# Batch loops written out as straight programs in a transformer layer kernel

## What was changed

The helper that ran a body for all batches becomes a plain Python loop, which writes out the body for all 8 batches. `b` is then a number and not a register, so each address and each wait value is a constant. The transfer queue's loop is written out in the same way. The helper `wait_apart` was a wait followed by an increment of a semaphore that nobody reads; the increment and the semaphore go. The operations of each engine, their order and their waits stay.

```diff
         def batches(eng, body):
-            with eng.Fori(0, NB - 1) as b:
+            for b in range(NB):
                 for c in range(NC):
-                    body(b, c, True)
-            for c in range(NC):
-                body(NB - 1, c, False)
+                    body(b, c, b < NB - 1)
...
         def wait_apart(eng, counter, value):
             eng.wait_ge(counter, value)
-            eng.sem_inc(waits_apart, 1)
...
-        waits_apart = sem("waits_apart")
...
-            with sp.Fori(0, NB - 2) as b:
-                batch(b, True)
-            batch(NB - 2, False)
-            batch(NB - 1, False)
+            for b in range(NB):
+                batch(b, b < NB - 2)
```

## What the kernel has to compute

```python
# tokenizer
out = jnp.einsum('bnd,ed->bne', patches, W) + b + pos
h = jnp.concatenate([h, txt], axis=1)                   # (8, 1101, 256)
# attention, on _layernorm(h)
q = src @ Wq.T + bq;  k = src @ Wk.T + bk;  v = src @ Wv.T + bv
scores = jnp.einsum('bid,bjd->bij', q, k) * scale       # masked where q or k of feature 0 is 0
out = jnp.einsum('bij,bjd->bid', softmax(scores), v) @ Wo.T + bo
# experts, on _layernorm(h); routing from the mean over the tokens of each batch
h = gelu(jnp.einsum('nd,edf->enf', xf, W1) + b1)        # 256 -> 512
y = jnp.einsum('enf,efd->end', h, W2) + b2              # 512 -> 256
out = _layer_norm(weighted sum of the top 2 + x, gamma, beta)
# both parts are added to h
```

## Baseline

| what | before |
|---|---|
| median of 3 runs | 1221.49 us (1220.01 to 1224.14) |
| profiled execution, its time | 1223.77 us |
| its span in the trace | 1222.0 us |
| mean granted TensorE clock | 0.965 |
| TensorE matmul busy | 1152.4 us, 94% |
| VectorE busy | 931.6 us, 76% |
| ScalarE busy | 567.7 us, 46% |
| GpSimd busy | 460.5 us, 38% |
| instruction queues q14 and q8 | 55 packets, 0.45 MB; 17 packets, 0.28 MB |

### One profiled run, no edit

One profiled execution on the slowest core, in us unless ns is written; L12 is line 12 of the kernel. 1 busy time (PEld: TensorE's weight loads), 2 busy tenths in 40 slices (PEclk: granted clock), 3 DMA queues, 4 the chain that ended last, 5 costly groups with the idle time before them and its releaser, 6 DMA issues.

```text
span 1222.0 us, 27760 instructions
## 1 busy us (share of the span) xinstructions
PE 1152.4 (94%) x8062; PEld 1113.5 (91%) x8062; DVE 931.6 (76%) x2390; ACT 567.7 (46%) x1174; POOL 460.5 (38%) x937
## 2 busy tenths in 40 slices
PE   7789999999999999999999998499999999999998
PEld 6679989999989999899899998499999999999998
DVE  4758878878778787788788754568788888878885
ACT  2333434433434333334343432476666656667652
POOL 3313434433333434333344333334344344424432
PEclk9689989999999999999999999699999999999999
DMA  5000000000000000000000000412130303113000
GB/s 153 1 1 1 2 1 0 0 1 0 0 1 0 1 1 1 1 1 0 1 0 0 1 1 1 151 27 85 35 97 26 93 21 101 56 59 101 26 21 29
DMA packets 38843, 33.59 MB, mean 27 GB/s; under 512 B 12195, under 2 KB 34419, under 8 KB 38771
## 3 DMA queue, kind: packets, MB, share of 16 engines
q1 hardware_dynamic: 38771, 32.86, 8.7%
HBM read 23.83 MB, written 9.02 MB: 27 GB/s over the span
## 4 chain that ended last, share of the span: by engine, by line
PE 59%; DVE 20%; issue 10%; ACT 5%; DVEq 2%; POOL 1%; DMA 1%; SPq 1%; ACTq 0%; POOLq 0%
PE ps L1192 22%; PE ps L1263 18%; PE ps L1406 11%; PE ps L1132 5%; DVE xn L800 3%; DVE yb L1030 2%; PE ps L1197 2%; ACT gel L693 2%; ACT PT_hi L618 1%; DVE h_lo L1006 1%; DVE PT_lo L926 1%; DVE zs L885 1%; DVE st L888 1%; POOL x2s L521 1%; DVE yb L1025 1%
## 5 line engine op out<-in xcount | busy, mean ns | idle before, releaser
L1263 PE MATMUL ps<-V_hi,PT_hi 128*128 (+5 forms) x648 | 189.1, 292 | 0.0
L1263 PE MATMUL ps<-V_lo,PT_hi 128*128 (+5 forms) x648 | 186.8, 288 | 0.0
L1263 PE MATMUL ps<-V_hi,PT_lo 128*128 (+5 forms) x648 | 186.6, 288 | 0.0
L591 ACT ACTIVATE probs<-ps,smax 128x1101 f32<-128x1101 f32 (+1 forms) x72 | 85.0, 1181 | 212.9 <-DVE smax L860 212.9
L1406 PE MATMUL ps<-w_hi,h_hi 128*128 (+3 forms) x576 | 169.1, 294 | 8.3 <-DVE h_lo L1006 8.3
L693 ACT ACTIVATE gel<-ps,b_cur 128x384 f32<-128x384 f32 (+1 forms) x192 | 106.5, 555 | 124.4 <-PE ps L1192 76.3
L1406 PE MATMUL ps<-w_lo,h_hi 128*128 (+3 forms) x576 | 162.0, 281 | 0.0
L1406 PE MATMUL ps<-w_hi,h_lo 128*128 (+3 forms) x576 | 161.9, 281 | 0.0
L1192 PE MATMUL ps<-xT_hi,G_hi 128*128 (+3 forms) x432 | 149.8, 347 | 1.3 <-DVE G_lo L845 1.3
L1192 PE MATMUL ps<-xT_lo,G_hi 128*128 (+3 forms) x432 | 143.5, 332 | 0.0
L1192 PE MATMUL ps<-xT_hi,G_lo 128*128 (+3 forms) x432 | 143.4, 332 | 0.0
(11 more groups left out here) (179 smaller groups left out, 2876.8 us busy)
## 6 DMA issues: line engine op xcount, KB each, us to landing
w_raw<-in_L_ffn_W SPq DMA_DIRECT2D x32, 512.0 KB, 5.7
out<-yb SPq DMA_DIRECT2D x64, 128.0 KB, 1.7
b_raw<-in_L_ffn_b SPq DMA_DIRECT2D x16, 128.0 KB, 5.9
img<-in_x SPq DMA_DIRECT2D x2, 784.0 KB, 5.4
posb<-in_L_tok_pos SPq DMA_DIRECT2D x1, 1024.0 KB, 8.8
Z<-in_txt SPq DMA_DIRECT2D x1, 616.0 KB
out<-yb SPq DMA_DIRECT2D x8, 77.0 KB
wq_sb<-in_L_attn_Wq SPq DMA_DIRECT2D x1, 256.0 KB, 6.2
```

The source lines that it names most:

```text
L591: act.activation(probs[0:r, 0:S].rearrange("p (a b) -> p a b", b=SW), scores[0:r], ACT.Exp, bias=smax[0:r, j, 2:3], scale=SCALE, accum_out ...
L1263: m = pe.matmul(ps[0:r, OB, 0:D], PT[0:kr, kt, 0:r], v_at(V, b, kt, kr), start=(n == 0), stop=(n == 3 * NT - 1))
```

## On the chip

New time over old: 0.9753, so faster.

The change makes the kernel faster: 1191.38 us, median of four runs (1188.87 to 1196.67), against 1222.45 us for the kernel before (1220.01 to 1224.14, four runs). The ratio is 0.9753 with a 95% interval of 0.9715 to 0.9791, so about 31 us are gone. The profiled execution of after took 1188.87 us (span 1187.1 us), the fastest of its four; that of before has a span of 1222.0 us.

What follows compares the result with a forecast made beforehand. TensorE was taken to bound both loops. From 1221.5 us, 19 us came off for attention's back-edges and 2 us for small expert-pass gains: 1200.5 us, predicted as 1201 us, range 1190 to 1212.

Steps and rivals of the forecast that it cites:

- Six back-edges of attention cost TensorE 3.2 us each, 19 us.: Attention pass: each of six taken back-edges costs TensorE about 3.2 us, 19 us together, and straight code removes all of it.
- the rival: Whole kernel: straight code is fetched all along and stalls engines, 84 us less 19 saved, about 1286 us; slower: 0.07.
- At every edge the clock falls.: Attention back-edges: behind TensorE's wait for PT_lo the granted clock is 0.57, costing another 1.5 us each.
- In the expert pass one to two us; the wait for h_lo mostly stays, it comes from an operation that stretches while GpSimd works.: Expert pass: most of TensorE's 8.3 us wait for h_lo stays; 1 to 2 us counted for everything small.
- VectorE and ScalarE have slack in the expert pass.: Constant addresses and dropped increments shorten VectorE's and ScalarE's issue, but both have slack; no size of its own.
- TensorE's own pace doesn't change.: Both loops: TensorE's pace in the peeled batch is that of the loop, so no gain is counted there.

## Review

### Why the prediction was right, and where it was not

**Main cause.** The gain is VectorE's. With VectorE's program alone written out and all other engines still in their loops the kernel took 1191.8 us, like the 1191.4 us of the full change, from 1222.5 us. It has two parts of different kinds: about 19.5 us in the attention pass, where VectorE stopped for 2.9 us at each of six taken back-edges, and about 13 us in the expert pass, where there was no such gap and VectorE's register work and counter increments made it late: with the increments alone put back in straight code the pass was 6.9 us longer, with VectorE's loop alone put back there 9.9 us.

**"Six back-edges of attention cost TensorE 3.2 us each, 19 us."** Right in the sum: the six thirds of a batch that hold a back-edge got 18.2 us shorter together. The gap is VectorE's: with its attention loop alone put back, the same 17.3 us of gaps returned, and each begins at the end of VectorE's taken branch. That the pause has to do with fetching was named in the prediction only as the rival's premise, and it is right: the loop fetched its instructions again in each batch, six packets of 8 KB. VectorE's loop over the expert pass with two batches in its body (388 instructions) showed gaps of over 4 us at its two edges, and with one batch (201 instructions) none at six. The Trainium skill, Runtime: NRT & Kernel Launch, section "Instruction fetch mechanics", has it so: "A taken branch whose target isn't in the current 2-page window forces a DMA fetch of the target page before execution can continue". By that section the fetch of straight code is mostly hidden. These runs agree: no gap of that kind is left in the straight program, though the instruction queue that serves TensorE now moves 64 packets where it moved 17.

**"At every edge the clock falls."** Read off one edge and multiplied by six. It fell at four of the six; the thirds of a batch that hold those edges took 31.4 to 33.0 us and the other two 30.1 us, against 28.2 us without a back-edge. That the sum came out all the same is luck: the first edge was dearer (a mean clock of 0.50 over 5 us, where the others had 0.66), and made up for the two at which the clock held. The cost also isn't VectorE's gap alone: with only VectorE looping in the attention pass, TensorE waited 0.55 us an edge, the clock held, and the pass lost 5.1 us; with ScalarE and GpSimd looping too it waited 1.0 us, the clock fell at three edges, and the pass lost 13.9 us. What the rest, 5.6 us, divides into stays open.

**"In the expert pass one to two us; the wait for h_lo mostly stays, it comes from an operation that stretches while GpSimd works."** This is the step that failed: the pass got 13.1 us shorter. A stretched operation of VectorE beside GpSimd's work is there in both kernels (VectorE's timeline of before and of after, at the end of a batch; start us, us, engine, line, operation):

```profile
955.72 4.15 DVE L1030 SCALAR_TENSOR_TENSOR yb<-yb,rs,Z 128x256 f32<-128x256 f32 x1 [0.35 <-DVE yb L1025]
```

```profile
980.93 3.94 DVE L1018 SCALAR_TENSOR_TENSOR yb<-yb,mv,gamma_row 77x256 f32<-77x256 f32 x1
```

After the change it is the next operation in order that stretches, by as much (3.94 us), and TensorE waits for h_lo no more, so the stretching was not the cause. TensorE's wait lay at the second chunk of a batch, behind a run of short VectorE steps:

```profile
927.68 0.39 PE L1406 MATMUL ps<-w_hi,h_hi 128*128 x1 [1.34 <-DVE h_lo L1006]
```

The same four steps before and after:

```profile
951.34 0.43 DVE L1017 BATCH_NORM_STATS2 st<-yb 128x6 f32<-128x256 f32 x1
952.03 0.18 DVE L1019 BATCH_NORM_AGGREGATE mv<-st 128x2 f32<-128x6 f32 x1 [0.26 <-DVE st L1017]
952.13 0.46 DVE L1025 SCALAR_TENSOR_TENSOR yb<-yb,mv,gamma_row 128x256 f32<-128x256 f32 x1
952.93 0.49 DVE L1030 SCALAR_TENSOR_TENSOR yb<-yb,rs,Z 128x256 f32<-128x256 f32 x1 [0.35 <-DVE yb L1025]
```

```profile
976.23 0.43 DVE L1010 BATCH_NORM_STATS2 st<-yb 128x6 f32<-128x256 f32 x1
976.69 0.18 DVE L1012 BATCH_NORM_AGGREGATE mv<-st 128x2 f32<-128x6 f32 x1
976.79 0.45 DVE L1018 SCALAR_TENSOR_TENSOR yb<-yb,mv,gamma_row 128x256 f32<-128x256 f32 x1
977.38 0.49 DVE L1023 SCALAR_TENSOR_TENSOR yb<-yb,rs,Z 128x256 f32<-128x256 f32 x1
```

From the first step's start to the last one's it is 1.59 us before and 1.15 us after. Such savings add up: VectorE began the h_lo of the second chunk 9.7 us after TensorE began that chunk's first layer, and now begins it 7.3 us after. The two starts of before, then of after:

```profile
916.83 0.34 PE L1192 MATMUL ps<-xf_hi,w_hi 128*128 x1
926.55 2.90 DVE L1006 TENSOR_TENSOR h_lo<-gel,h_hi 128x384 fp32r<-128x384 f32 x5
```

```profile
996.39 0.34 PE L1185 MATMUL ps<-xf_hi,w_hi 128*128 128x384 f32 x1
1003.68 2.49 DVE L999 TENSOR_TENSOR h_lo<-gel,h_hi 128x384 fp32r<-128x384 f32 x4
```

GpSimd's additions to x2s stand between those steps and h_lo. They take as long as before (2.50 and 2.51 us) and begin 2.5 us earlier after the start of the layer, as VectorE's statistics that they follow do, so GpSimd only passed VectorE's lateness on. Putting back the dropped increments alone, all code straight, cost 6.9 us of the pass; putting back VectorE's loop there, with registers and increments, cost 9.9 us.

**"VectorE and ScalarE have slack in the expert pass."** Wrong, and the same mistake. A busy share of 76% says nothing of slack: TensorE already waited for VectorE's h_lo in six batches of the kernel before, 8.3 us in all. For ScalarE it did hold: with ScalarE, GpSimd and TensorE in their loops and VectorE straight, the expert pass lost nothing (365.5 against 365.4 us).

**"TensorE's own pace doesn't change."** Right as far as the medians show: with TensorE in its loop and VectorE straight the kernel took 1191.8 us, against 1191.4.

**The rival, straight code that stalls on fetching at many places,** did not happen: TensorE is without idle time over whole batches of the expert pass (52.12 of 52.12 us).

**The size.** Forecast 1201 us, measured 1191.4 us, 31 us saved where 21 were forecast. Attention came out as forecast (19 against 19.5), and the expert pass gave 13 in place of about 2. The measured time lies near the low end of the stated range of 1190 to 1212 us, which was wide enough for a term that was sized at a sixth of what it was. The two passes sum to 32.6 us in the profiled executions, 1.5 us more than the medians; the stretch before the first batch differs by more than that from run to run.

### What to carry to other kernels

Where an engine pauses for "issue" at the same line once an iteration, look at the instruction queue beside it. In this kernel a body that was fetched again in each iteration cost a pause, and straight code or a body of half the length had none. On the engine that the bottleneck waits for, bookkeeping is real time: increments that nobody reads cost this kernel 6.9 us in one pass and 9 us by the medians. A wait of the bottleneck engine that recurs in each batch is worth more than its idle time (0.4 us of idle time went with a batch longer by 1.03 us, 1.4 us with one longer by 1.94 us), and the engine that it names has no slack, whatever its busy share.

### What was not expected of the hardware

- A pause of 2.9 us on VectorE cost TensorE 0.8 us a back-edge with VectorE alone in its loop and 3.0 us with all engines in theirs. Of six waits of about 1.4 us in the attention pass, four were followed by a low clock (means of 0.50 and 0.66 over 5 us) and two were not; the waits of 1.4 us in the expert pass were not either (1.00 over a whole batch). Behind waits of 0.55 us the clock held at all six back-edges, and behind waits of 1.0 us it fell at three of six.
- The two instruction queues move packets of different size: 64 packets are 1.05 MB, 16 KB each, on the one, and 43 are 0.35 MB, 8 KB each, on the other. The first is TensorE's: it moved 17 packets wherever TensorE looped and 64 wherever it was straight, whatever the others did. TensorE's attention body, with some 610 matmuls and as many weight loads, was not fetched again in its loop (no packet on its queue from 152 to 690 us in the kernel before), while VectorE's, with some 206 operations (406 instructions with waits and register work), was, and paused for it.
- In the kernel with two batches to an expert body the pause was 4.2 to 4.5 us, not 2.9, while the experts' weights were being loaded; whether the load is the reason was not tried.
